# A fused patch, attention and expert kernel: the second batch's layer norm, transposes and values are moved ahead

## What was changed

The patch stage normalizes both batches. In the attention stage VectorE and GpSimd lose the statistics and the normalization of batch 1. TensorE transposes batch 1's tokens and computes its values right after batch 0's values, ahead of the first stacks; the filling there is cut from 10 matmuls to 3 behind the transposes and 2 ahead of the stacks. In the period, batch 1's queries and keys for token tiles 0 and 1 both come ahead of the repeated transposes of q. ScalarE's copies follow the new order.

```diff
--- before.py
+++ after.py
@@ -289,8 +289,9 @@
             for u in range(B):
                 pool.wait_ge(img_shifted[u], 2)
 
-            pool.wait_ge(var_ready, 1)
-            pool.tensor_tensor(rstd[:], var[:], half[:, 0:QT], ALU.pow).then_inc(rstd_ready, 1)
+            for u in range(B):
+                pool.wait_ge(var_ready, u + 1)
+                pool.tensor_tensor(rstd[:], var[:], half[:, 0:QT], ALU.pow).then_inc(rstd_ready, 1)
 
         @block.scalar
         def _(act):
@@ -461,9 +462,8 @@
                 for t, r in ((0, P), (1, TILE1)):
                     dve.tensor_tensor(hb[u][0:r, t, :], bank[u * 2 + t][0:r, 0:D], posb[0:r, t, :], ALU.add
                                       ).then_inc(emb_ready, 1)
-                if u == 0:
-                    layernorm(u)
-                    normalize(u)
+                layernorm(u)
+                normalize(u)
 
 
 def keep_clock_bf16(pe, bank, zeros, n):
@@ -548,9 +548,9 @@
 
         xn0, xAh, xAl, xBs, nmt0 = tokens
         stats = a.sb("stats", [P, QT, 6])
-        mv = [a.sb(f"mv{k}", [P, QT, 2]) for k in range(2)]
-        var = [a.sb(f"var{k}", [P, QT]) for k in range(2)]
-        rstd = [a.sb(f"rstd{k}", [P, QT]) for k in range(2)]
+        mv = a.sb("mv", [P, QT, 2])
+        var = a.sb("var", [P, QT])
+        rstd = a.sb("rstd", [P, QT])
         late_loaded = a.sem("late_loaded")
         warm = a.sb("warm", [1, 1])
         half = a.sb("half", [P, SLOTS_PER])
@@ -587,7 +587,7 @@
         block = ctx.enter_context(nc.Block())
 
         VN, SN = 70, 94
-        WARM_FIRST, WARM_AGAIN = 10, 6
+        WARM_FIRST, WARM_STACKS, WARM_AGAIN = 3, 2, 6
         WARM_PAIR, WARM_MIDDLE, WARM_LAST, WARM_SCORES, WARM_OUT = 1, 2, 3, 4, 3
         V_FIRST = 19
         V_ALONE = 15
@@ -613,8 +613,6 @@
 
             pool.memset(half[:], -0.5).then_inc(half_set, 1)
             pool.wait_ge(half_set, 1)
-            pool.wait_ge(var_ready, 1)
-            pool.tensor_tensor(rstd[0][:], var[0][:], half[:, 0:QT], ALU.pow).then_inc(rstd_ready, 1)
 
             duplicates(1, 1)
             parts = (P, DB)
@@ -630,8 +628,8 @@
             pool.wait_ge(phi_high, 3)
             for k, (low, high, r) in enumerate(((phAl, phAh, P), (phBl, phBs, DB))):
                 pool.tensor_tensor(low[0:r].bitcast(F32R), phiT[0:r, k, :], high[0:r, :], ALU.subtract).then_inc(phi_low, 1)
-            pool.wait_ge(var_ready, 2)
-            pool.tensor_tensor(rstd[1][:], var[1][:], half[:, 0:QT], ALU.pow).then_inc(rstd_ready, 1)
+            pool.wait_ge(var_ready, 1)
+            pool.tensor_tensor(rstd[:], var[:], half[:, 0:QT], ALU.pow).then_inc(rstd_ready, 1)
 
         @block.tensor
         def _(pe):
@@ -676,6 +674,11 @@
                 for _ in range(n):
                     pe.matmul(o[:, 0:D], ident[:], wa[:, 0, :], start=True, stop=True)
 
+            def keep_warm_bank(n):
+
+                pe.wait_ge(v_freed, v.value(RING))
+                keep_warm(vbank[v.n % RING], n)
+
             def stack_T(u, first, p, warm=0, sources=()):
 
                 o = s.take()
@@ -692,7 +695,7 @@
 
                 for p in pairs:
                     if p == 0:
-                        stack_T(u, 0, p, WARM_FIRST if b == 0 else 0,
+                        stack_T(u, 0, p, WARM_STACKS if b == 0 else 0,
                                 ((dup_ready, QT * (b + 1)), (rope_ready, QT * (b + 1))))
                     else:
                         stack_T(u, 0, p, WARM_PAIR if b == 0 and p % 2 == 1 else 0)
@@ -826,7 +829,7 @@
 
             def tokens_T():
 
-                pe.wait_ge(xn_ready, 2 * QT)
+                pe.wait_ge(xn_ready, QT)
                 assert v.n == V_TOKENS
                 for c0, r in ((0, P), (P, DB)):
                     o = v.take()
@@ -852,16 +855,11 @@
             def period(b, u, prepare=True, transpose=True):
                 w = 1 - u
                 maxima(u, MIDDLE_MAXES[:4], WARM_MIDDLE)
-                if prepare:
-                    pe.wait_ge(s_freed, s.read())
-                    values(w, (0, 1))
                 maxima(u, MIDDLE_MAXES[4:])
                 if prepare:
-                    values(w, (2,))
                     queries_keys(w, 0)
+                    queries_keys(w, 1)
                 q_T_again(b, u)
-                if prepare:
-                    queries_keys(w, 1)
                 scores(u, 0, 0 if prepare else WARM_SCORES)
                 if prepare:
                     queries_keys(w, 2)
@@ -921,9 +919,13 @@
                 queries_keys(0, t)
             values(0, (0, 1))
             values(0, (2,))
+            layer_in(1, 1)
+            at["xT"] = s.n
+            keep_warm_bank(WARM_FIRST)
+            pe.wait_ge(s_freed, s.read(at["xT"]))
+            values(1, (0, 1))
+            values(1, (2,))
             pairs_in(0, 0, range(PAIRS))
-            pe.wait_ge(xn_ready, QT)
-            layer_in(1, 1)
             pe.wait_ge(s_freed, s.read(at["qk", PAIRS - 1]))
             maxima(0, LAST_MAXES[-1])
             maxima(0, FIRST_MAXES)
@@ -984,9 +986,6 @@
 
             def period(u, prepare=True, transpose=True):
                 w = 1 - u
-                if prepare:
-                    values(w, 0, 2)
-                    values(w, 2, 1)
                 stacks(range(PAIRS), qT[u])
                 exps(u, 0)
                 if not prepare:
@@ -1031,8 +1030,10 @@
             values(0, 0, 2)
             high(2)
             values(0, 2, 1)
+            two_parts(xTa[1], xTb[1])
+            values(1, 0, 2)
+            values(1, 2, 1)
             stacks(range(PAIRS), qT[0], kT[0])
-            two_parts(xTa[1], xTb[1])
             period(0, transpose=False)
             phAh, _, phBs, _ = phis
             act.wait_ge(phi_scaled, 2)
@@ -1135,20 +1136,20 @@
                     dve.wait_ge(v_filled, v.filled())
                     dve.tensor_tensor(h2[u][0:r, t, :], o[0:r, 0:D], hb[u][0:r, t, :], ALU.add).then_inc(v_freed, 1)
 
-            def statistics(k, src):
+            def statistics(src):
 
                 for t in range(QT):
                     dve.bn_stats(stats[:, t, :], src[:, t, :]).then_inc(stats_ready, 1)
-                dve.wait_ge(stats_ready, QT * (k + 1))
-                for t in range(QT):
-                    dve.bn_aggr(mv[k][:, t, :], stats[:, t, :]).then_inc(mv_ready, 1)
-                dve.wait_ge(mv_ready, QT * (k + 1))
-                dve.tensor_scalar(var[k][:], mv[k][:, :, 1], LN_EPS, None, ALU.add).then_inc(var_ready, 1)
-
-            def normalize(k, dst, src):
-                dve.wait_ge(rstd_ready, k + 1)
-                for t in range(QT):
-                    dve.tensor_scalar(dst[:, t, 0:D], src[:, t, :], mv[k][:, t, 0:1], rstd[k][:, t:t + 1],
+                dve.wait_ge(stats_ready, QT)
+                for t in range(QT):
+                    dve.bn_aggr(mv[:, t, :], stats[:, t, :]).then_inc(mv_ready, 1)
+                dve.wait_ge(mv_ready, QT)
+                dve.tensor_scalar(var[:], mv[:, :, 1], LN_EPS, None, ALU.add).then_inc(var_ready, 1)
+
+            def normalize(dst, src):
+                dve.wait_ge(rstd_ready, 1)
+                for t in range(QT):
+                    dve.tensor_scalar(dst[:, t, 0:D], src[:, t, :], mv[:, t, 0:1], rstd[:, t:t + 1],
                                       ALU.subtract, ALU.mult).then_inc(xn_ready, 1)
 
             def low_parts():
@@ -1183,8 +1184,8 @@
                     rotate(w)
                     phi_sums(0)
                 else:
-                    statistics(1, h2[0])
-                    normalize(1, xn0, h2[0])
+                    statistics(h2[0])
+                    normalize(xn0, h2[0])
                     low_parts()
                 attended(u, 0)
                 if prepare:
@@ -1213,9 +1214,7 @@
 
             dve.memset(xn0[:, :, D:D + 1], 1.0)
 
-            statistics(0, hb[1])
             rotate_first()
-            normalize(0, xn[1], hb[1])
             for p in range(PAIRS):
                 maxima(0, LAST_MAXES[p])
             maxima(0, FIRST_MAXES)
```

## The computation

```python
h = concatenate([tok(x), txt], axis=1)             # 16 batches, 325 tokens, 192 features
h = h + attn(layernorm(h))                         # 12 heads of 16, causal, rotary positions
h = h + ffn(layernorm(h))                          # soft mixture of 64 experts with 16 slots each

def attn(x):                                       # the part that the change touches
    q, k, v = rope(x @ Wq.T + bq), rope(x @ Wk.T + bk), x @ Wv.T + bv
    s = q @ k.T / 4 + causal                       # for each head
    return softmax(s) @ v @ Wo.T + bo
```

## Where the time went without the edit

| what | value |
|---|---|
| time, median of 3 runs | 294.74 us (292.04 to 295.04) |
| profiled execution: time, span of its slowest core | 293.38 us, 291.6 us |
| busy share PE, DVE, ACT, POOL | 87%, 46%, 35%, 18% |
| mean granted clock of the 8 cores | 0.964 to 0.980 |
| attention stage, first instructions after the patch stage | 41.47 us |
| transposes of batch 1's tokens | 61.07 to 61.78 us |
| values of batch 1 between the middle maxima | 66.65 to 68.06 us and 68.81 to 69.56 us |
| queries and keys of batch 1, token tile 1 | 74.54 to 75.90 us |
| first scores on TensorE | 75.90 us |

### Its profile

The page is one execution under the profiler, slowest core; times in us unless marked ns, Lnnn a source line. Parts: engine busy times, 40 slices in busy tenths (PEclk is TensorE's granted clock), DMA queues, the critical chain, the costliest instruction groups (busy, mean ns, idle before and its releaser), DMA issues. The chain is left out here.

```text
span 291.6 us, 7057 instructions; the slowest of 8 cores (284.7 to 291.6 us)
## 1 busy us (share of the span) xinstructions
PE 255.1 (87%) x2679; PEld 191.7 (66%) x2679; DVE 133.2 (46%) x345; ACT 102.2 (35%) x224; POOL 52.1 (18%) x95
## 2 busy tenths in 40 slices
PE   7998989999989888899899899847699599969973
PEld 2687967878657667557875898843366267718752
DVE  6338426678597672225752669653112022102124
ACT  2203067641675607733356676042201101101110
POOL 6101100000118561000510002113503123200000
PEclk9999999999999999999999999995879799989999
DMA  6594002000000000000499998639699799989302
GB/s 114 70 166 126 3 21 61 2 0 2 2 2 0 3 0 2 0 2 1 130 317 316 323 339 269 257 99 315 218 299 328 250 305 333 327 301 361 123 2 70
DMA packets 14226, 42.75 MB, mean 147 GB/s; under 512 B 1301, under 2 KB 5930, under 8 KB 14194
## 3 DMA queue, kind: packets, MB, share of 16 engines
q1 hardware_dynamic: 13564, 41.90, 45.9%
q10 hardware_dynamic: 630, 0.40, 0.6%
HBM read 41.80 MB, written 0.50 MB: 145 GB/s over the span
## 5 line engine op out<-in xcount | busy, mean ns | idle before, releaser
L1969 DVE COPY ex_hT<-ex_tbank 128x384 f32<-128x384 f32 x16 | 8.9, 557 | 38.9 <-PE ex_tbank L1883 38.9
L1102 DVE TENSOR_REDUCE at_mx<-at_vbank 128x1 f32<-128x326 f32 (+2 forms) x44 | 22.4, 555 | 8.5 <-PE at_vbank L724 8.5
L1914 PE MATMUL ex_cbank<-ys,e2s 128*128 128x193 f32 (+1 forms) x96 | 18.7, 333 | 2.7 <-DVE ys L1973 2.7
L1973 DVE COPY_PREDICATED ys<-all_second,ex_ybank 128x192 f32<-128x192 int32 x16 | 5.1, 372 | 31.3 <-ACT ys L1952 31.3
L1952 ACT COPY ys<-ex_ybank 128x192 f32<-128x192 f32 x16 | 4.3, 323 | 41.2 <-PE ex_ybank L1900 41.2
L1944 ACT ACTIVATE ex_hid<-ex_hbank 128x384 f32<-128x384 f32 x16 | 7.0, 488 | 31.1 <-PE ex_hbank L1858 31.1
L1914 PEld LDWEIGHTS ex_cbank<-ys,e2s 128*128 128x128 f32 (+1 forms) x96 | 15.2, 183 | 3.7 <-issue 3.2
L958 ACT CAST at_qT<-at_sbank 128x384 fp32r<-128x384 f32 x24 | 10.5, 492 | 17.1 <-PE at_sbank L687 17.1
L1900 PE MATMUL ex_ybank<-wt_w,ex_hT 64*32 64x192 f32 x480 | 14.5, 354 | 0.8 <-DVE ex_hT L1969 0.8
L1883 PEld LDWEIGHTS ex_tbank<-all_ident,ex_hid 128*128 128x128 f32 x48 | 7.9, 228 | 9.2 <-issue 9.0
L687 PE MATMUL at_sbank<-attn_identr,attn_stk 128*128 128x128 f32 x108 | 12.6, 255 | 0.1
(11 more groups left out here) (296 smaller groups left out, 626.6 us busy)
## 6 DMA issues: line engine op xcount, KB each, us to landing
wt_w<-in_L_ffn_w_dram SPq DMA_DIRECT2D x18, 1152.0 KB, 7.6
late<-in_L_ffn_w_dram SPq DMA_DIRECT2D x6, 1152.0 KB, 7.5
after_phi<-in_L_ffn_w_dram SPq DMA_DIRECT2D x4, 1152.0 KB, 7.8
all_lg<-in_L_ffn_w_dram SPq DMA_DIRECT2D x2, 1152.0 KB, 7.6
ex_w1last<-in_L_ffn_w_dram SPq DMA_DIRECT2D x2, 1152.0 KB, 7.5
pt_img<-in_x_dram SPq DMA_DIRECT2D x6, 196.0 KB, 7.1
phi_in<-in_L_ffn_phi_dram SPq DMA_DIRECT2D x1, 768.0 KB, 7.5
pt_pw_a<-in_L_tok_proj_w_dram SPq DMA_DIRECT2D x1, 216.0 KB, 2.8
```

The source lines that it names most:

```text
L1102: dve.tensor_reduce(mx[u][:, t, h0:h0 + 2 * n - 1:2], o[:, 0:n * keys].rearrange("p (n k) -> p n k", n=n), AX.X, ALU.max).then_inc(v_freed, 1)
L1914: mm = pe.matmul(cbank[t][0:r, b * (D + 1):(b + 1) * (D + 1)], e2s[b][:, i, t * P:t * P + r], ys[:, b, i % YS, :], start=(i == 0 and b == ...
L1969: dve.tensor_copy(hT[:, DT * half:DT * half + DT, :], tbank[:, 0:HID].rearrange("p (t c) -> p t c", t=DT)).then_inc(t_read, 1)
```

## Expected

Up to the first scores, only the three compute engines, each waiting for the next in turn, were taken to bound the kernel. Terms 1.0 + 2.9 - 0.6 gave plus 3.3 us, so 298.0 us, range 295.4 to 300.2 us.

## On the chip

The kernel now needs 5.0% more time.

The kernel after takes 307.63 us (median of 4 runs, 306.56 to 308.21) for 294.16 us before, at 1.0496 of before (95% interval 1.0400 to 1.0592). The profiled execution took 306.56 us, with spans of 295.4 to 304.9 us and mean granted clocks of 0.925 to 0.957 on its cores.

What follows compares the result with a forecast made beforehand.

Steps and rivals of the forecast that it cites:

- Boundary: Entry to the attention stage: the second norm ends after TensorE's last filling matmul, so all engines enter later, plus 1.0 us.
- First stacks: Before the first stacks: batch 1's values wait for ScalarE's copies of its transposed tokens, so the stacks start later, plus 2.9 us.
- 54.15 + 1.95 + 0.65: Start of the first stacks: copies done at 54.15 us, twelve value passes 1.95 us, four filling passes 0.65 us; near 56.85 us.
- Given back: First stacks to first scores: transposes and values leave the maxima, repeated stacks come 0.4 us earlier; together minus 0.6 us.
- the moved query pass was largely hidden behind ScalarE's casts: Ahead of the scores: moving this pass costs little, as six ScalarE casts of 2.39 us largely hid it.
- Later stages only shift: After the first scores: the exponentials pace the scores, weights' transfers start with the following stage, so nothing more is added.
- The strongest way to a faster kernel: Attention stage: without ScalarE's queue or a VectorE limit, 2.85 us of TensorE work leaves against 1.0 us; about 293 us.

## Afterwards

### Why the prediction was right in its direction and wrong in its size

The forecast was 298.0 us, slower, with 1.0 us at the stage boundary, 2.9 us ahead of the first stacks (the transposes of batch 0's rotated queries and keys), 0.6 us given back up to the first scores, and later stages that only shift. The kernel took 307.63 us, outside the range of 295.4 to 300.2 us. In means of the 8 profiled cores it is 13.0 us more, which split so:

- **Boundary, forecast 1.0 us: 1.03 us.** The second norm takes 4.36 us on VectorE and ends behind TensorE's filling. With the norm moved alone the stage began 0.8 us later, but the time was 1.0004 of before (0.9964 to 1.0044): what it costs the whole kernel is within noise.
- **First stacks, forecast 2.9 us: 2.9 us.** The second batch's values wait for ScalarE, which copies their transposes only after its work for the first batch; the stacks start 15.15 us into the stage for 12.26 us. The forecast's own terms (54.15 + 1.95 + 0.65) come to 56.75 us and not to its 56.85 us, so to 2.8 us.
- **Given back, forecast 0.6 us: 0.1 us.** On the cores whose clock stayed full up to the scores, first stacks to first scores took 21.9 us for 22.0 us. The step that the moved query pass was largely hidden behind ScalarE's casts was wrong: in its new place it stands in front of the filling and the repeated transposes that those casts wait for. Moved alone in the kernel before it brought the scores 1.2 us later; put back in the kernel after it left 20.7 us for the same stretch, so the moved values give back 1.3 us and the pass takes 1.2 us.
- **"Later stages only shift", and with it a clock taken as full: wrong, 9.1 us.** This is the step that failed. The forecast gave the clock no term and no reason for leaving it out. The 9.1 us are 5.4 us of lower clock up to dispatch and 4.1 us in the expert stage, less 0.3 us that came back between scores and dispatch.

**The main cause is TensorE's granted clock.** On all 8 cores it fell from full to half (0.50) in the attention stage, where it had been 1.00 throughout before: four cores at 66 to 68 us, between the last stacks and the middle maxima (the second group of the products from which VectorE takes the softmax's row maxima), seven at 82 to 84 us, beside the scores, 10.2 to 20.5 us in all on a core. Dispatch, the stage behind attention, began 8.9 us later on the mean core. The order alone makes 3.5 us of it, read from cores that ran the same order at full clock (21.9 us from stacks to scores, 63.7 us from scores to dispatch); the other 5.4 us is clock. The change had taken real matmuls from exactly these places: the transposes behind the last stacks and the values between the middle maxima from the first, a query pass between the repeated transposes and the scores from the second, where 1.11 us of idle time came in its place. For the second place this was shown both ways. With the query pass alone moved in the kernel before, all 8 cores fell at 76.3 to 78.9 us and the time was 1.0179 of before (1.0125 to 1.0232); with it put back in the kernel after, the falls beside the scores were gone on all cores. For the first place it was shown by filling alone: with filling matmuls in both places the clock was 1.00 on all cores up to dispatch. Between two kernels with the order of after and programs of one length, that filling took the time from 1.0381 of before (1.0300 to 1.0462) to 1.0196 (1.0128 to 1.0264). The Trainium skill, page "TensorE: Matmul & The Clock Gate", section "Part 1: The HAM clock gate", says that the clock gate passes the full rate of 2.4 GHz or half of it, 1.2 GHz, and half of it after the engine has been idle. The traces of this stage show 1.00 and 0.50; here the engine was not idle for long but paused, for 0.52 us ahead of the first place and for 1.11 us ahead of the scores.

**The other part, 4.1 us, is in the expert stage, whose code is unchanged.** TensorE pauses there for up to 4.05 us in the middle of a matmul group while one instruction packet comes in between packets of weights. Such pauses, in which the profile shows nothing that TensorE waits for, stand in both kernels, 6.1 us on the mean core before and 7.8 us after, and where they stand follows from the number of instructions ahead; the change shortened TensorE's program by 20. Most of the rest, 2.2 us, is busy time, with the granted clock at 0.50 for 17.5 us of the stage (13.1 us before). With 32 waits that wait for nothing at the head of the kernel before, nothing else changed, a pause of 4.47 us stood in another matmul group and the time was 1.0119 of before (1.0052 to 1.0187), 3.5 us. With 20 of them in the kernel after, the expert stage went from 94.7 to 91.5 us: the pauses to 6.2 us, the busy time from 74.8 to 73.4 us. So the length of the program brings on most of both; why the clock of this stage goes with it was not tried apart. The Trainium skill, page "Runtime: NRT & Kernel Launch", section "Instruction fetch mechanics", says that instructions come in blocks of 16 KiB, 256 of them, and that crossing into the next is mostly hidden. Size and spacing agree with the traces; here, beside a saturated weight stream, it was not hidden, and the measurement decides.

The two together: filling matmuls and a program as long as before brought the kernel with the new order to 1.0196 of before (297.78 us in a session where before took 292.74 us). What remains, 1.96% or 5.7 us, is near the 3.5 us of order and the 1.4 us that the filling itself puts ahead of the scores. The forecast's sum of 3.3 us was near the 3.5 us that the order costs at full clock, in part by luck, as 0.5 us too much given back ahead of the scores met 0.3 us behind them that it had not counted.

The strongest way to a faster kernel that was named, 2.85 us of TensorE work leaving the path, failed at ScalarE: it reached the second batch's copies at 53.6 us, after its own queue, and TensorE waited 0.99 us for them.

Open: whether the pauses of 0.99 and 0.52 us or the missing matmuls themselves weigh more in the fall at 66 to 68 us was not tried apart. The four cores that fell there were those whose attention stage began first (first transposes up to 42.08 us; the others from 42.15 us), and so it was in two other runs with that order; why so small a difference decides is open.

### What to carry to other kernels

Work moved off a busy engine also moves what kept its clock up: before moving matmuls, list the places that lose them, and look at the granted clock there on every core, not on the slowest alone. Filling of the same length put back in those places tells a loss of clock from a loss by order. A pass that looks hidden behind another engine is only free where it stands; ahead of the work that this engine waits for it is on the path. When a stage that was not edited becomes slower, look for pauses inside matmul groups beside an instruction packet, and rerun with a few empty instructions at the head before blaming the edit.

### What was not expected of the hardware

- A fall lasted 10.2 or 13.7 us although TensorE was busy again at once: on core 0 after it was busy for 16.42 of the 17 us that hold the fall.
- A query pass of 1.3 us, moved by some 4 us, changed the clock of all 8 cores: 1.8% of the kernel.
- 32 empty waits at the start cost 1.2%, all of it behind 200 us, by where an instruction packet had to come in between weights (a pause of 1.7 to 5.3 us at one and the same line on all 8 cores).
- The idle time of 1.47 us at the stage boundary left the clock at 1.00, whereas 1.11 us ahead of the scores did not: the length of one pause does not foretell a fall.
- Cores with the same order of work split by when their attention stage began: of 24 cores in three runs all 12 with first transposes up to 42.08 us fell at 66 to 68 us, and none of the 12 from 42.15 us on.
